# Last stage: down projection scaled and added to the residual by one VectorE instruction in place of a ScalarE and a GpSimd one

## The diff under test

ScalarE's `scale_down` and GpSimd's `finish` go. VectorE gets a `finish` of its own, which reads `ps_d`, scales it by row, adds `H` and writes `res`. It stands in VectorE's turn between `multiply(t)` and `add_projection(t + 3)`. TensorE's wait for `ps_d` to be read is now on that instruction.

```diff
-        scaled = m.sem("scaled")
...
-            def finish(t, b):
-
-                count = reg(t + 1)
-                pool.wait_ge(consts, 4)
-                pool.wait_ge(scaled, count)
-                nc.gpsimd.tensor_tensor(res[b][:, :], res[b][:, :], H[:, bass.ds(t, 1), :], ALU.add)\
-                    .then_inc(res_done, 1)
-
             def turn(t, b):
...
-                if exists(t - 1):
-                    finish(t - 1, 1 - b)
...
                 if exists(t - 1):
                     if not isinstance(t, int) or t > 1:
-                        pe.wait_ge(scaled, t - 1)
+                        pe.wait_ge(res_done, t - 1)
                     down(t - 1)
...
-            def scale_down(t, b):
-                act.wait_ge(down_done, t + 1)
-                act.wait_ge(down_scale_done, t + 1)
-                act.wait_ge(stored[b], 16 * (t // 2 + 1) if isinstance(t, int) else 8 * (t - b) + 16)
-                nc.scalar.activation(res[b][:, :], ps_d[:, :], ACT.Copy, scale=down_scale[b][:, :])\
-                    .then_inc(scaled, 1)
...
-                if exists(t - 1):
-                    scale_down(t - 1, 1 - b)
...
+            def finish(t, b):
+                dve.wait_ge(down_scale_done, t + 1)
+                dve.wait_ge(down_done, t + 1)
+                dve.wait_ge(stored[b], 16 * (t // 2 + 1) if isinstance(t, int) else 8 * (t - b) + 16)
+                v.scalar_tensor_tensor(res[b][:, :], ps_d[:, :], down_scale[b][:, :], H[:, bass.ds(t, 1), :],
+                                       ALU.mult, ALU.add).then_inc(res_done, 1)
+
             def turn(t, b):
...
                 if exists(t):
                     multiply(t, b)
+                if exists(t - 1):
+                    finish(t - 1, 1 - b)
                 if exists(t + 3):
                     add_projection(t + 3)
```

## The computation

```python
def _L1_ffn_ref(x, w_gate, w_up, w_down):
    def _weight_quant(w):
        scale = 1.0 / jnp.clip(jnp.mean(jnp.abs(w)), 1e-05)
        wq = jnp.clip(jnp.round(w * scale), -1.0, 1.0) / scale
        return w + jax.lax.stop_gradient(wq - w)
    def _act_quant(x):
        scale = 127.0 / jnp.clip(jnp.max(jnp.abs(x), axis=-1, keepdims=True), 1e-05)
        xq = jnp.clip(jnp.round(x * scale), -128.0, 127.0) / scale
        return x + jax.lax.stop_gradient(xq - x)
    def _bitlinear(x, w):
        return jnp.einsum('bsi,oi->bso', _act_quant(x), _weight_quant(w))
    gate = jax.nn.silu(_bitlinear(x, w_gate))
    up = _bitlinear(x, w_up)
    return _bitlinear(gate * up, w_down)
...
h = h + _L1_attn_ref(_layernorm(h, axis=-1), ...)
h = h + _L1_ffn_ref(_layernorm(h, axis=-1), L1_ffn_w_gate, L1_ffn_w_up, L1_ffn_w_down)
```

## Where the time went without the edit

| | |
|---|---|
| median of 3 runs | 2452.58 us (2450.56 to 2459.4) |
| profiled execution: time, span | 2453.09 us, 2451.3 us |
| mean granted TensorE clock, whole span | 0.922 |
| busy over the span: TensorE, VectorE, ScalarE, GpSimd | 85%, 76%, 42%, 37% |
| 2280 to 2360 us (last stage): TensorE busy, granted clock | 60.72 us, 0.98 |
| the same stretch: VectorE, ScalarE, GpSimd busy | 73.48, 59.40, 43.50 us |

### One profiled run, no edit

The page is one execution under the profiler, slowest core; times in us unless marked ns, Lnnn a source line. Parts: engine busy times, 40 slices in busy tenths (PEclk is TensorE's granted clock), DMA queues, the critical chain, the costliest instruction groups (busy, mean ns, idle before and its releaser), DMA issues. The chain is left out here.

```text
span 2451.3 us, 42371 instructions
## 1 busy us (share of the span) xinstructions
PE 2079.2 (85%) x13670; PEld 1732.0 (71%) x13670; DVE 1858.2 (76%) x4171; ACT 1030.6 (42%) x1843; POOL 896.3 (37%) x1213
## 2 busy tenths in 40 slices
PE   6976798987656899999999999986979999965776
PEld 4654676766555899999999999875756666633443
DVE  4874999999364688888889999786945566637997
ACT  1111333333222455555565556421124455525776
POOL 1555898986337000000000000174553343403554
PEclk9997999999558899999999999998969999967998
DMA  2114000000102544344566666230000000010000
GB/s 61 58 37 185 1 0 0 0 0 0 46 33 103 171 149 149 127 144 155 159 213 214 212 209 213 65 102 27 0 2 3 2 2 2 2 51 14 19 21 20
DMA packets 81776, 181.98 MB, mean 74 GB/s; under 512 B 11598, under 2 KB 48527, under 8 KB 80288
## 3 DMA queue, kind: packets, MB, share of 16 engines
q1 hardware_dynamic: 64544, 153.62, 20.2%
q0 software_dynamic: 6272, 16.85, 2.2%
q10 hardware_dynamic: 10880, 10.49, 1.2%
HBM read 147.02 MB, written 33.64 MB: 74 GB/s over the span
## 5 line engine op out<-in xcount | busy, mean ns | idle before, releaser
L1244 PE MATMUL ex_ps_up<-ex_xThigh,ex_highrouted 128*128 128x256 f32 x1280 | 366.5, 286 | 1.6 <-DVE ex_glc L1358 1.1
L1244 PE MATMUL ex_ps_up<-ex_xThigh,ex_lowrouted 128*128 128x256 f32 x1280 | 360.3, 281 | 0.0
L1244 PE MATMUL ex_ps_up<-ex_xTlow,ex_highrouted 128*128 128x256 f32 x1280 | 360.1, 281 | 0.0
L1215 POOL DMA_INDIRECT xn<-ys_dram,place x66 | 65.3, 989 | 797.9 <-DMA ys_dram<-ex_yrow 778.1
L1244 PEld LDWEIGHTS ex_ps_up<-ex_xThigh,ex_highrouted 128*128 128x128 f32 x1280 | 240.9, 188 | 8.9 <-issue 8.9
L1244 PEld LDWEIGHTS ex_ps_up<-ex_xTlow,ex_highrouted 128*128 128x128 f32 x1280 | 241.1, 188 | 0.0
L1244 PEld LDWEIGHTS ex_ps_up<-ex_xThigh,ex_lowrouted 128*128 128x128 f32 x1280 | 240.9, 188 | 0.0
L1339 DVE TENSOR_TENSOR ex_lowrouted<-shared_w,ex_highrouted 128x1024 fp32r<-128x1024 f32 x160 | 194.8, 1218 | 36.6 <-ACT ex_highrouted L1282 36.6
L1300 ACT ACTIVATE ex_th<-ex_glc 128x256 f32<-128x256 f32 x228 | 95.2, 418 | 282.0 <-DVE ex_glc L1358 282.0
L2043 DVE CUSTOM_DVE_ANT_0 at_ps_s<-at_ps_s,at_later_key 128x258 f32<-128x258 f32 (+1 forms) x512 | 168.8, 388 | 43.3 <-PE at_ps_s L1885 41.9
L579 PE MATMUL rec_ps_sk<-rec_T,rec_ident 128*128 128x256 f32 (+1 forms) x512 | 137.6, 429 | 68.3 <-DVE rec_T L716 68.3
(11 more groups left out here) (303 smaller groups left out, 5390.9 us busy)
## 6 DMA issues: line engine op xcount, KB each, us to landing
shared_w<-experts_dram SPq DMA_DIRECT2D x160, 512.0 KB, 3.7
ex_wt<-experts_dram SPq DMA_DIRECT2D x40, 520.0 KB, 3.9
xs_dram<-rec_zero_rows SPq DMA_DIRECT2D x10, 1024.0 KB, 12.2
ex_xrow<-xs_dram SPq DMA_DIRECT2D x40, 256.0 KB, 3.1
ys_dram<-ex_yrow ACTq DMA_DIRECT2D x40, 256.0 KB, 3.0
ex_b<-experts_b_dram SPq DMA_DIRECT2D x41, 128.0 KB, 3.5
tok_xa<-tok_x_dram SPq DMA_DIRECT2D x16, 260.0 KB
tok_xr<-tok_xr_dram SPq DMA_DIRECT2D x16, 256.0 KB, 2.8
```

The costliest lines, as they stand in the source:

```text
L1215: pool.indirect_dma_start(out=routed[0:n, t % RING, k, :], out_offset=None, in_=ys, in_offset=bass.IndirectOffsetOnAxis(ap=place[k][0:n, t ...
L1244: last = nc.tensor.matmul(ps_up[h % 2][:, w, k, :], w13[part][t.kind][:, h, c, w, k, :], xT[x_part][t.b][:, c, :], start=c == 0 and part = ...
```

## On the chip

Change in run time: +3.4%.

The kernel takes 2536.8 us after the change (2530.4 to 2539.5, 6 runs), against 2454.2 us before in the same comparison: ratio 1.0335, 95% interval 1.0309 to 1.0361. It is 82.6 us slower.

What follows compares the result with a forecast made beforehand. VectorE was taken to set the pace in the last stage, with its wait for the down projection closing a ring with TensorE. 2453 + 46 (longer turns) + 10 (low clock) gave about 2508 us; range 2488 to 2540.

Steps and rivals of the forecast that it cites:

- a ring: Last stage, VectorE and TensorE: 4.4 us, 0.6 us and 3.3 us, put at 8.0 against 6.5 us a turn, 46 us.
- three terms: The sum for the whole kernel: 2453 us before, 46 us for the longer turns, 10 us for TensorE's low clock.
- The upper part of the range: Whole kernel: times towards 2540 us, meant for more turns at TensorE's low clock.
- VectorE sets the pace: Last stage: VectorE busy 73.5 of 80 us; 0.47 us off ScalarE and about 1 us off GpSimd gain nothing.
- The strongest way to not slower: Last stage: earlier projection, no wait, up to 0.4 us gained against 0.48; about 2455 us; chance within 0.5% 0.04.
- The added instruction takes 0.48 us: VectorE's turn, last stage: one more instruction of 0.48 us; 0.2 us back from less stretching without GpSimd's add.
- TensorE's low clock adds 10 us: Last stage: up projection 3.13 us after idle time against 1.89; one turn in four, 1.24 times 8, 10 us.

## Looking back

### Why the kernel is 82.6 us slower: the prediction, point by point

The main cause is where the new instruction stands in VectorE's order. It waits for the down projection of tile t-1 ahead of work on which that tile's own successors depend, so VectorE and TensorE wait for each other once in every turn: a ring, and no turn can be shorter than the sum of its parts. With only that wait put into the kernel before, and no instruction added, it took 2514.6 us against 2454.3, 60 of the 82. With the same instruction done a turn later, where its operand is long there, the kernel took 2460.2 us. About 51 of the 82.6 us are this ring at TensorE's high clock, and about 32 are the low clock that TensorE's idle time in it brings: with transposes that compute nothing put into TensorE's waits of the changed kernel, the clock stayed high and it took 2505.0 us, 31.8 less.

The forecast was 2508 us, in 2488 to 2540 (its three terms add up to 2509); 2536.8 was measured. The upper part of the range was meant for more turns at the low clock, and it was these that brought the time there.

- *VectorE sets the pace, so what leaves ScalarE and GpSimd is off the path.* Held. VectorE was busy 73.5 of 80 us before. The strongest way to not slower was that the down projection would come earlier once the other engines are relieved. It did not: from the end of the scaling of `z` to the end of the down projection at the high clock it is 4.38 us before (2303.40 to 2307.78) and 4.38 us after (2315.82 to 2320.20).
- *The added instruction takes 0.48 us, and VectorE gets back 0.2 us where GpSimd's add had stretched its instructions.* Held: it took 483 ns. What comes back was 0.3 us in the kernel that does it one turn later, where two VectorE instructions fell from 854 to 753 ns and from 614 to 403 ns. The Trainium skill, "SBUF — State Buffer", section "Who interferes with whom", has it that a VectorE instruction that uses both of its port pairs and one of GpSimd contend for one of the pairs, and that the one that issues first holds it for its whole length. The trace of the kernel before agrees on which of the two is slowed: the normalisation that began 0.15 us ahead of GpSimd's add took 0.41 us, and the one that began 0.51 us after it 0.81 us. That the second stood still until the add had ended these rows do not show: it ended 0.16 us after the add, and it takes 0.41 us itself. The timeline of the kernel before:

```profile
2303.48 0.41 DVE L2486 TENSOR_SCALAR ff_xn<-H,ff_mv,ff_rstd 128x256 f32 x1
2303.63 0.85 POOL L2269 TENSOR_TENSOR ff_res<-ff_res,H 128x256 f32<-128x256 f32 x1
...
2309.41 1.16 POOL L2269 TENSOR_TENSOR ff_res<-ff_res,H 128x256 f32<-128x256 f32 x1
...
2309.92 0.81 DVE L2486 TENSOR_SCALAR ff_xn<-H,ff_mv,ff_rstd 128x256 f32 x1
```

- *The wait closes a ring of about 8.0 us against 6.5, 46 us in all.* Held, and slightly low. With the clock held high by the transposes in TensorE's waits the turns took 7.86 and 8.27 us in alternation, and the kernel 50.7 us more than before. The 46 us count from a single turn of 6.59 us; from the mean of 6.44 us they would be 51. With the instruction moved to the end of VectorE's turn, behind the residual add and the two instructions of its statistics, the ring sums to 6.8 us; the mean turn was 6.78 us and the kernel took 2469.2.
- *TensorE's low clock adds 10 us, one turn in four at 1.24 us more.* This is the term that was mis-sized. The transposes in TensorE's waits brought back 31.8 us. Of 31 up projections (gate and up together, all tiles but the first two) 19 were slow, over 2 us long, not one in four, and the up projection is not alone in the ring. Over 27 turns of the kernel after, the up projection was busy 76.6 us (53.7 before, scaled from 28 turns), the transposes of `z` 23.6 (17.5) and the down projection 31.4 (28.0), 32.4 us more together. The prediction priced one of the three, and its share of one turn in four rests on no count: 3 of 31 were slow in the kernel before, where no ring was closed.

What TensorE did before the clock fell: in a turn of the changed kernel it stands still for 1.8 to 1.9 us ahead of the attention projection and again for about 1.4 us ahead of the transposes of `z`, and the granted clock from 2280 to 2360 us was 0.80, a mean of its two levels. With these gaps partly filled by the transposes it was 1.00 in the same stretch. The Trainium skill, "TensorE: Matmul & The Clock Gate", section "A second HAM failure mode: psum-queue depth-cycling", tells of a kernel in which TensorE idled briefly between groups of matmuls often enough to swing between the two levels; this trace agrees, with up projections of 3.62 and 1.89 us in two turns that follow each other.

What stays open: with the wait alone the kernel takes 22 us less than with the change. About 13 of these should be the instruction's own length in the ring and the rest more turns at the low clock. The 13 are an estimate: turns at the high clock take 7.63 and 7.69 us with the wait alone and 7.86 and 8.27 us with the change and the transposes in TensorE's waits, 0.4 us more on the mean, over 32 turns. The division was not tried by itself.

### What to carry to other kernels

An instruction moved to another engine brings its waits along, and on an engine that works in order they hold up all that stands behind it: before moving it, take from the timeline when its operand is there and when the new engine comes to that place, and if the operand is later, sum the ring that this closes. In a software pipeline the remedy is to let it lag by a turn, where the same instruction cost about 6 us in place of 82. Where a ring runs through TensorE, price all of its work in the ring at the low clock too, since the wait itself makes the idle time that lowers it.

### What was not expected of the hardware

Thirty-six transposes a turn that compute nothing, about 2.3 us of TensorE's time (1.06 and 1.28 us), made the changed kernel 31.8 us faster, since they stood in idle time and the granted clock went from 0.80 to 1.00. The gaps that had let it fall were short: two a turn, of 1.9 and 1.4 us, and 2.1 us at the longest from 2260 to 2420 us. In the kernel with the instruction at the end of VectorE's turn, with gaps of 0.5 and 1.5 us on TensorE, the clock stayed at 1.00 in the same stretch.
